# A transformer layer on eight cores: more buffers for x and the |w| sums, forms and first W_out units moved, last FFN slab read in place

### What is the reference?

```python
def attn(x, W_qkv, W_out, b_out):             # per token: 16 heads attend to each other
    q, k, v = split((x @ W_qkv).reshape(b, s, 3, 16, 128))
    w = softmax(einsum('bshd,bsHd->bshH', q, k) / sqrt(128), axis=-1)
    return einsum('bshH,bsHd->bshd', w, v).reshape(b, s, 2048) @ W_out + b_out

def quantize(w):                              # ternary weights
    return clip(round(w / (mean(abs(w)) + 1e-8)), -1, 1)

def ffn(x, w1, w2, w3):                       # 2048 -> 5632 -> 2048
    hidden = sigmoid(x @ quantize(w1).T) * (x @ quantize(w2).T)
    return hidden @ quantize(w3).T

x = x + layernorm(attn(layernorm(x), W_qkv, W_out, b_out))
x = x + layernorm(ffn(layernorm(x), w1, w2, w3))
```

### What does the change do?

- x has eight places instead of two, in the region that Q takes later; the first tile's load stands ahead of the constants, and the W_v loads wait for it.
- The slabs of the |w| sums have eight places up to the 120th (two regions that are free at the time) and two after it; loads are asked for up to six slots ahead, and the sums are spread over other slots: 42, 62, 32 and 40 in the four loops instead of 40, 48, 32 and 56.
- The V gathers of the attention are asked for one slot earlier, the first two of the second half before its loop.
- The first three W_out units run twelve of their sixteen products in the slots ahead of the loop.
- T2's transposes run two slots later; the scaling of w2, the writing of its first slab and the second slab's forms run inside the W_out loop.
- The hidden slab made last is not sent to DRAM; the last stage reads it from `hst`. The first hidden tiles are loaded earlier.

```diff
-GA = {n: n - 24 for n in range(24, 64)}
-GB = {u: 40 + (u - u // 4) for u in range(64) if u % 4 != 3}
-GC = {u: 88 + u // 2 for u in range(0, 64, 2)}
-GD = {k: 120 + k for k in range(56)}
+GA = {n: n - 22 for n in range(22, 64)}
+GB = {u: 42 + i for i, u in enumerate(u for u in range(64) if u not in (32, 63))}
+GC = {u: 104 + u // 2 for u in range(0, 64, 2)}
+GD = {k: 136 + (k + 5) * 5 // 7 for k in range(-5, 51) if (k + 5) * 5 // 7 != (k + 4) * 5 // 7}
...
-    xs = [AT(f"xs{i}", [128, D], F32, 177152 + 8192 * i) for i in range(2)]
+    xs = [AT(f"xs{i}", [128, D], F32, R2 + 8192 * i) for i in range(8)]
-    gsl = [AT(f"gsl{i}", [128, 1024], F32, 201728 + 4096 * i) for i in range(2)]
+    gsl = [[AT(f"gsl{r}{i}", [128, 1024], F32, o + 4096 * i) for i in range(n)] for r, (o, n) in enumerate(((R2, 8), (WR, 8), (201728, 2)))]
+    g_place = lambda q: gsl[0][q % 8] if q < 42 else gsl[1][q % 8] if q < 120 else gsl[2][q % 2]
...
         def sync_prog(e):
+            e.dma_start(out=xs[0][:], in_=x_in[0:128, :]).then_inc(x0_ld[0], 16)
...
             def g_load(q):
-                if q >= 2:
-                    e.wait_ge(g_abs, q - 1)
-                else:
-                    e.wait_ge(b_row, 2)
+                if q == 0:
+                    e.wait_ge(ln_app, 12)
+                elif q == 42:
+                    e.wait_ge(mm, 64)
+                elif q == 120:
+                    e.wait_ge(b_row, 2)
+                if q >= 122:
+                    e.wait_ge(g_abs, q - 1)
+                elif 8 <= q < 120:
+                    e.wait_ge(g_abs, q - 7)
...
             for n in range(64):
                 v_store(n)
-                g_upto(n + 2)
+                g_upto(min(n + 6, 63))
             for u in range(64):
-                g_upto(64 + u + 2)
+                g_upto(64 + u + 6)
             for u in range(64):
-                if u - 1 in SC0:
-                    vg_load(SC0[u - 1])
+                if u in SC0:
+                    vg_load(SC0[u])
+                if u == 60:
+                    vg_load(32)
+                if u == 61:
+                    vg_load(33)
...
             def h_load(t):
...
-            for i in range(2):
-                x_load(i)
+            e.dma_start(out=xs[1][:], in_=x_in[128:256, :]).then_inc(x0_ld[1], 16)
...
-                if s % 2 == 1:
+                if s % 2 == 1 and s < 43:
                     e.wait_ge(f_mul, 4 * w2_units(v + 1))
                     e.dma_start(out=hscr[8 * c:8 * c + 8, :, s // 2, :].rearrange("t p f -> p t f"),
+                if v == 85:
+                    h_load(0)
...
         def gpsimd_prog(e):
             def x_load(i):
-                e.wait_ge(ln_app, i - 1)
+                if i >= 8:
+                    e.wait_ge(ln_app, i - 7)
...
+            e.wait_ge(x0_ld[0], 16)
             for b in range(4):
                 if b == 1:
-                    for i in range(2, 5):
+                    for i in range(2, 8):
                         x_load(i)
                 if b == 2:
-                    for i in range(5, 16):
+                    for i in range(8, 16):
                         x_load(i)
                     e.wait_ge(mm, 24)
...
             for k in range(-PRE, 64):          # ScalarE
-                if k >= 8 and k % 4 < 2:
-                    t2_evict(2 * (k // 4 - 2) + k % 4)
+                if k >= 10 and k % 4 >= 2:
+                    t2_evict(2 * (k // 4 - 2) + k % 4 - 2)
...
-                if k == 59:
+                if k == 55:
                     e.wait_ge(rt_ld, 48)
                     w_round(2, rt)
-                if k == 61:
-                    e.wait_ge(rs_ld, 16)
-                    w_round(3, raw[1])
+                if k == 57:
+                    w_write(2, rt)
+                if k == 60:
+                    e.wait_ge(rt_ld, 64)
+                    w_round(3, rt)
+                if k == 62:
+                    w_write(3, rt)
...
-                if k == 57:                     # VectorE
+                if k == 53:
                     gamma(1, 6)
-                if k == 60:
+                if k == 56:
                     clip(2, rt)
-                if k == 62:
-                    clip(3, raw[1])
+                if k == 61:
+                    clip(3, rt)
+                if k == 63:
+                    forms(1)
...
                 if v == 0:
-                    forms(1)
                     u_make(15)
...
+            def wo_rows(k, h0, h1):             # TensorE
+                i, blk = divmod(k, 4)
+                g = 192 + k
+                if h0 == 0:
+                    bank_free(e, g)
+                    e.wait_ge(a_mx, 4 * i + 4)
+                at = at_tile(i // 8, i % 8)
+                for h in range(h0, h1):
+                    if k == 0 and h % 4 == 0:
+                        e.wait_ge(wo_ld[h // 4], 64)
+                    nc.tensor.matmul(pb[g % 3][:], at[:, 128 * h:128 * h + 128],
+                                     wout[h // 8][:, (h % 8) * D + blk * 512:(h % 8) * D + blk * 512 + 512], start=(h == 0), stop=False)
             for k in range(-PRE, 64):
                 attn_slot(SC1, k, 32)
                 if k < 0:
+                    if 1 - PRE <= k <= 3 - PRE:
+                        wo_rows(k + PRE - 1, 0, 12)
                     continue
-                if k >= 8 and k % 4 < 2:
-                    t2_transpose(2 * (k // 4 - 2) + k % 4)
+                if k >= 10 and k % 4 >= 2:
+                    t2_transpose(2 * (k // 4 - 2) + k % 4 - 2)
...
-                for h in range(16):
...
+                wo_rows(k, 12 if k < 3 else 0, 16)
...
+            hid = lambda t, k: (hb[t % 3][:, 128 * k:128 * k + 128] if k < 42 else
+                                hst[t // 8][:, (t % 8) * 256 + (k - 42) * 128:(t % 8) * 256 + (k - 42) * 128 + 128])
```

More of the change, by code:

```diff
@@ L114, in build_program @@
     uscr = nc.dram_tensor("uscr", [T, D], BF16, kind="Internal")
-    hscr = nc.dram_tensor("hscr", [16, 128, NM, 256], BF16, kind="Internal")
+    hscr = nc.dram_tensor("hscr", [16, 128, NM - 1, 256], BF16, kind="Internal")
     w3q = nc.dram_tensor("w3q", [44, 128, D], F8, kind="Internal")
@@ L171, in build_program @@
     T2 = [AT("T2a", [128, 16384], BF16, R2), AT("T2b", [128, 16384], BF16, R0)]
-    AF_ = [AT("aform0", [128, 7168], BF16, R3), AT("aform1", [128, 7168], BF16, WR)]
+    afa = AT("aform0", [128, 6144], BF16, 197632)
+    afb = AT("aform06", [128, 1024], BF16, 161792)
+    af1 = AT("aform1", [128, 7168], BF16, WR)
+    aform = lambda s, q: af1[:, q * 1024:q * 1024 + 1024] if s % 2 == 0 else afa[:, q * 1024:q * 1024 + 1024] if q < 6 else afb[:]
     S1 = [AT("S1a", [128, 4096], BF16, 166912), AT("S1b", [128, 4096], BF16, R1)]
@@ L181, in build_program @@
     c11 = [AT(f"c11{i}", [128, 512], F32, 157696 + 2048 * i) for i in range(2)]
-    m2s = [AT("m2s0", [128, 512], F32, 161792), AT("m2s1", [128, 512], F32, 199680)]
-    raw = [AT(f"raw{i}", [128, 2048], F32, o) for i, o in enumerate((R3 + 14336, 201728, 175104, 183296))]
-    hst = [AT(f"hst{i}", [128, 2048], BF16, 191488 + 4096 * i) for i in range(2)]
+    m2s = [AT("m2s0", [128, 512], F32, R3 + 12288), AT("m2s1", [128, 512], F32, 195584)]
+    raw = [AT(f"raw{i}", [128, 2048], F32, o) for i, o in enumerate((R3 + 14336, R3, 175104, 183296))]
+    hst = [AT("hst0", [128, 2048], BF16, 191488), AT("hst1", [128, 2048], BF16, R3 + 8192)]
     q8 = AT("q8", [128, D], F8, 209920)
@@ L188, in build_program @@
     w3b = AT("w3b", [128, 28 * D], F8, 0)
-    hb = [AT(f"hb{i}", [128, 5632], BF16, o) for i, o in enumerate((166912, 178176, WR))]
-    ob = [AT(f"ob{i}", [128, D], F32, R3 + 8192 * i) for i in range(2)]
-    uf = [AT(f"uf{i}", [128, D], BF16, R3 + 16384 + 4096 * i) for i in range(2)]
+    hb = [AT(f"hb{i}", [128, 5376], BF16, o) for i, o in enumerate((WR, 166912, 178176))]
+    ob = [AT(f"ob{i}", [128, D], F32, WR + 14336 + 8192 * i) for i in range(2)]
+    uf = [AT(f"uf{i}", [128, D], BF16, 197632 + 4096 * i) for i in range(2)]
     at_tile = lambda c, i: at0[c][:] if i == 0 else QR[c][:, (i - 1) * 2048:i * 2048]
@@ L203, in build_program @@
         x0_ld = [S(f"x0_ld{i}") for i in range(2)]
-        x_ld = [S(f"x_ld{i}") for i in range(2)]
+        x_ld = [S(f"x_ld{i}") for i in range(8)]
         wv_ld = [[S(f"wv_ld{i}{q}") for q in range(4)] for i in range(2)]
         v_st = [S(f"v_st{i}") for i in range(4)]
-        g_ld = [S(f"g_ld{i}") for i in range(2)]
+        g_ld = [S(f"g_ld{i}") for i in range(8)]
+        gc_ld = [S(f"gc_ld{i}") for i in range(2)]
         qk_ld = [S(f"qk_ld{i}") for i in range(3)]
@@ L213, in build_program @@
         rt_ld = S("rt_ld")
-        rs_ld = S("rs_ld")
         raw_ld = [S(f"raw_ld{i}") for i in range(4)]
@@ L333, in g_load @@
                 wi, r = divmod(q, 88)
-                if q >= 2:
+                if q == 0:
[5 more added lines that the diff above has]
+                if q >= 122:
                     e.wait_ge(g_abs, q - 1)
```

(103 more changed lines are left out.)

3 lines of the change are left out of this document (removed).

### What does the profiler show before the change?

The page is one execution under the profiler, slowest core; times in us unless marked ns, Lnnn a source line. Parts: engine busy times, 40 slices in busy tenths (PEclk is TensorE's granted clock), DMA queues, the critical chain, the costliest instruction groups (busy, mean ns, idle before and its releaser), DMA issues.

```text
span 2945.7 us, 38782 instructions; the slowest of 8 cores (2919.0 to 2945.7 us)
## 1 busy us (share of the span) xinstructions
PE 2720.5 (92%) x13088; PEld 1251.6 (42%) x13190; DVE 1284.6 (44%) x1953; ACT 1305.8 (44%) x2083; POOL 157.6 (5%) x274
## 2 busy tenths in 40 slices
PE   3676999999978989799999999999999799999998
PEld 1232444445434444344444444444444344444443
DVE  2330000133546776766666677777776111111111
ACT  1232543245436665457665668787875000000000
POOL 0000000000010000201100000000000000000000
PEclk8788999999989999899999999999999899999997
DMA  6329777766696567246665556666663822222210
GB/s 149 101 78 190 204 184 188 196 169 156 161 171 177 153 179 216 79 170 247 231 224 193 193 188 220 220 211 220 221 214 108 262 73 74 83 83 82 83 63 29
DMA packets 180648, 474.48 MB, mean 161 GB/s; under 512 B 48356, under 2 KB 101604, under 8 KB 149736
## 3 DMA queue, kind: packets, MB, share of 16 engines
q0 software_dynamic: 38304, 253.77, 30.9%
q1 hardware_dynamic: 142152, 218.23, 23.8%
HBM read 462.50 MB, written 68.16 MB: 180 GB/s over the span
## 4 chain that ended last, share of the span: by engine, by line
PE 79%; DMA 8%; DVE 6%; issue 3%; ACT 2%; SPq 0%; DVEq 0%; ACTq 0%; POOLq 0%
PE pb L1274 35%; PE pb L1330 21%; PE pb L1177 15%; PE pb L1210 4%; DMA xs<-x 4%; PE pb L1241 3%; DMA gsl<-w 3%; DVE stats L780 1%; DMA avg<-vscr 1%; DVE ustats L856 1%; ACT ae L580 1%; DVE t L795 1%; DMA hb<-hscr 1%; DVE pb L811 1%; DVE sm L813 0%
## 5 line engine op out<-in xcount | busy, mean ns | idle before, releaser
L1177 PE MATMUL pb<-XT,qkw 128*128 128x512 bf16 x1999 | 448.3, 379 | 2.6
L1330 PE MATMUL pb<-w3b,hb 128*128 128x512 fp8e4 x1792 | 400.4, 386 | 0.0
L1274 PE MATMUL pb<-T2b,aform 128*128 128x512 bf16 x1408 | 320.3, 380 | 6.6 <-DVE S1b L917 5.9
L1274 PE MATMUL pb<-T2a,aform 128*128 128x512 bf16 x1408 | 320.4, 381 | 0.5 <-ACT yb L679 0.5
L545 ACT ACTIVATE sm<-sm 128x1 f32<-128x1 f32 x64 | 19.0, 296 | 677.5 <-DVE sm L1102 517.2
L1210 PE MATMUL pb<-wvb,XT 128*128 128x512 bf16 x1001 | 245.5, 407 | 54.8 <-ACT vst L647 40.0
L1177 PEld LDWEIGHTS pb<-XT,qkw 128*128 128x128 bf16 x2048 | 197.9, 98 | 227.7
L1330 PEld LDWEIGHTS pb<-w3b,hb 128*128 128x128 bf16 x1792 | 177.8, 99 | 219.5 <-issue 34.5
L572 ACT ACTIVATE gsl<-gsl 128x1024 f32<-128x1024 f32 x176 | 185.6, 1054 | 183.0 <-DMA gsl<-w 182.6
L1096 DVE BATCH_NORM_STATS2 stats<-pb 128x6 f32<-128x512 f32 x64 | 40.2, 687 | 502.4 <-PE pb L1330 502.4
L1330 PE MATMUL pb<-w3a,hb 128*128 128x512 fp8e4 x1024 | 230.9, 387 | 15.1 <-DMA hb<-hscr 15.1
(11 more groups left out here) (124 smaller groups left out, 3255.6 us busy)
## 6 DMA issues: line engine op xcount, KB each, us to landing
raw<-w POOLq DMA_DIRECT2D x172, 1024.0 KB, 6.8
gsl<-w SPq DMA_DIRECT2D x176, 512.0 KB, 5.1
qkw<-wqk POOLq DMA_DIRECT2D x32, 1024.0 KB, 10.0
hscr<-hst SPq DMA_DIRECT2D x44, 512.0 KB, 3.5
hb<-hscr SPq DMA_DIRECT2D x16, 1408.0 KB, 6.5
y<-ob SPq DMA_DIRECT2D x32, 512.0 KB, 2.8
xs<-x POOLq DMA_DIRECT2D x14, 1024.0 KB, 5.6
w3q<-q SPq DMA_DIRECT2D x44, 256.0 KB, 3.0
```

What stands on the lines that cost most here:

```text
L1177: op = nc.tensor.matmul(pb[g % 3][:], qkw[jj % 3][:, k * 256 + h * 128:k * 256 + h * 128 + 128], XT[c][:, s * 8192 + k * 512:s * 8192 + k ...
L1274: op = nc.tensor.matmul(pb[b0 + bank][:], buf[:, form * 1024 + k * 128:form * 1024 + k * 128 + 128], mov(k), start=(first and k == 0), sto ...
L1330: op = nc.tensor.matmul(pb[4 * (t % 2) + q][:], hb[t % 3][:, 128 * k:128 * k + 128], w3t(k)[:, 512 * q:512 * q + 512], start=(k == 0), sto ...
```

### What were the times without the change?

| | |
|---|---|
| time, median of three runs | 2959.29 us (2937.35 to 3247.5) |
| profiled execution, its own time | 2947.55 us |
| its span on the slowest core | 2945.7 us |
| TensorE busy | 2720.5 us (92%) |
| VectorE, ScalarE busy | 1284.6 us, 1305.8 us (44% each) |
| granted TensorE clock, mean of core 0 | 0.964 |
| chain that ended last | TensorE 79%, DMA 8%, VectorE 6%, issue 3% |
| moved by DMA | 474.48 MB, mean 161 GB/s |

### What did the forecast say?

TensorE sets the time, so only its waits can be won: 62 + 15 + 10 + 17 + 14 = 118 us, from the profiled 2947.6 to about 2830 us, range 2790 to 2875, with 0.93 for faster.

### What happened to the run time?

Faster: a run takes 3.1% less time than it did.

The changed kernel takes 2853.80 us (median of four runs, 2851.97 to 2855.52) against 2948.32 us before: a ratio of 0.9692 (95% interval 0.9639 to 0.9745). The profiled execution took 2852.14 us, its slowest core 2850.3 us. The ratios, and the medians given for the experiments, leave out runs in which the cores of a die had a lower clock; the run of 3247.5 us before is one, and without it the median before is 2937.35 us and the gain 83.6 us instead of 94.5.

What follows compares the result with a forecast made beforehand.

Steps and rivals of the forecast that it cites:

- 62 us from waits: V products: TensorE's waits for normalized x (51.9 us) and V's evictions (40.0 us) shrink to about 20 and 10 us.
- 15 us from a higher clock: V products: a denser TensorE should also hold a higher clock there, estimated at 15 us more.
- The x term: V products: eight places for x let loads run ahead; of 51.9 us of waits about 20 stay, 32 us won.
- The share of the slabs: V products: eight slab places cut TensorE's 40.0 us of waits for V's evictions to about 10, 30 us won.
- The rival way: First Q and K units: 62 instead of 48 slab loads stall ScalarE's evictions, giving back 70 us: about 2900; same 0.06.
- The 10 us from W_out products moved into the idle stretch: 850 to 900 us, TensorE idle 21.6 us: three units' first twelve products fill 7.8 us; with earlier V gathers, 10 us.
- The 17 us from later T2 transposes and early forms: Overlapping 18.8 us of waits for the normalized tile and 17.7 us idle between 1200 and 1250 us: 17 us won together.
- The 14 us for the hidden slab read in place: Last stage: reading the last slab in place removes the 15.1 us wait for the hidden tile; 14 us won.
- The starting point: The whole kernel's profiled time of 2947.6 us, from which the forecast subtracted its 118 us.
- the two terms around it: Around the W_out loop: 10 us from moved W_out products and earlier V gathers, 17 us from later T2 transposes and early forms.

### Why was the prediction right, and which of its terms were not?

The time fell inside the stated range (2853.80 us in 2790 to 2875), but 24 us above the 2830 us forecast. The main cause of the gain, 83.6 us (2937.35 to 2853.80 us, leaving out the one run before of 3247.5 us), is the eight places for x. With two places put back, and all else as changed, the V products end at 374.8 us instead of 310.8: 64.0 of the 78.7 us that they end earlier than before (389.5 us). With two places a tile could be fetched only when the one two places back had been applied, so each transfer stood in the chain. The step that failed is another: W_out products, moved into an idle stretch to win 10 us, helped to make that stretch and the loop behind it 12.5 us longer (343.0 to 355.5 us).

**The V products: right in sum, wrong in shares.** The prediction took 62 us from waits (32 from x, 30 from V's evictions) and 15 us from a higher clock, 77 us in all; 78.7 were measured, on one core 57.8 us less idle time and 22.3 us shorter matmuls. That the sum fits so well is partly luck, as its terms were off both ways. The x term was undersized: with two places put back 64.0 us are lost, idle time and clock together. The share of the slabs was overrated: with two places for them the V products lose only 8.3 us. And the sum had no term for the first tile, whose load now stands ahead of the constants: VectorE starts on it at 6.7 us instead of 16.4 (core 6), and the first V product starts 10.4 us earlier. (No run took this back alone, and the three don't add up exactly.)

The clock moved as forecast: between 40 and 120 us TensorE was busy for 46.0 us of 80 at a mean granted clock of 0.73 before, and for 64.5 us at 0.96 after; with two places for x put back it was 47.0 us at 0.79. A clock of 0.73 is there a mixture of the two levels, 1.2 GHz (0.50) and 2.4 GHz (1.00). The same stage before shows them unmixed on the same core: 0.50 from 288 to 301 us, where TensorE was busy for 2.8 us of 13, and 1.00 from 302 to 393 us, where it was busy for 90.6 of 91. The Trainium skill says that the default is the lower level, and that activity releases it ("TensorE: Matmul & The Clock Gate", Part 1: The HAM clock gate); these two stretches agree.

TensorE's waits for V's evictions fell from 40.0 to 22.8 us, not to the 10 forecast, because behind the slabs stood another wait, that of ScalarE for the V stores, which SyncE asks for in turn with the slabs (one took 35.5 us to land, where the median store of the whole run took 2.6). ScalarE's waits for transfers in the V products, on core 7 (us, times, longest), before:

```profile
ACT gsl L572 <- DMA gsl<-w: 74.9, 28, 25.7
```

and after:

```profile
ACT vst L669 <- DMA vscr<-vst: 52.6, 12, 23.1
```

With two slab places put back ScalarE waits 82.2 us for slabs again and only 8.0 for stores, and TensorE 26.9 us for the evictions: one wait takes the other's place.

**The rival way, that the slab loads saturate the queues in the first Q and K units and stall ScalarE: half right.** It was priced at 70 us, worked out from no row. The DMA share did rise there from 0.77 to 1.00, but TensorE's stage took 465.9 us against 466.0. The eight slab places are what carries it: with two places and the same 62 sums it takes 508.8 us, as ScalarE waits 188.6 us for slabs. So the slabs' places, which win little where the prediction put them, pay for moving sums into this stage.

**The 10 us from W_out products moved into the idle stretch: the step that failed.** The prediction read 21.6 us of idle TensorE as room for 7.8 us of products, since TensorE was idle. But those products need W_out, which was then still in flight on DMA engines at a share of 1.01, and TensorE works in order: the products waited 7.2 and 10.1 us for their weights, and the attention's next step, whose input was ready at 785.7 us, started behind them at 803.1. The third quarter of W_out, which the moved products end with, is asked for only some 20 us ahead of the last K product, at 759 us, and landed at 801 us. The trace before had a sign of it: there, on the slowest core, the first W_out unit still waited 1.9 us for the last quarter, 33 us after the last K product.

Four |w| sums, put in the same slots, did the like on ScalarE: it waited 14.8 us for slabs between 770 and 860 us with the attention's exps and evictions behind them, and TensorE 7.9 us for one of these evictions. The stretch up to the first finished W_out unit grew from 32.9 to 46.4 us. With the three units whole again the stretch from the last K product to the first FFN product fell by 4.9 us only, with the sums moved out by 4.6 us only, with both by 15.4 us, to 340.1 us against 343.0 before the change. The kernel with both edits takes 2836.76 us, a ratio of 0.9659 to before. What was missed is that an idle slot on an in-order engine is no room when the work put there can't start: then it lengthens the chain that made the slot.

**The 17 us from later T2 transposes and early forms: wrong in size, about 5 us.** The prediction put the waits for normalized tiles and the idle time at the FFN's start together at 17 us. In the kernel with both edits, whose W_out loop has the same units as before, the loop takes 308.0 us against 309.6, and the FFN's first stage, from its first product to its last, 1090.7 against 1093.8. Putting the forms back into the FFN changed the loop by -2.2 us and the FFN's whole first stage by -0.9, no loss. The waits were partly exchanged, as TensorE's waits inside the loop show on core 4 (line, what ended it, us, times, longest), before:

```profile
PE pb L1159 <- DMA avg<-vscr: 9.4, 6, 1.8
PE pb L1189 <- DVE yb L869: 7.5, 10, 3.2
PE pb L1189 <- ACT T2a L609: 6.5, 4, 1.6
PE pb L1195 <- DVE sm L878: 3.7, 1, 3.7
```

and with both edits:

```profile
PE pb L1178 <- DVE awt L857: 7.1, 4, 1.8
PE pb L1224 <- DVE sm L907: 6.5, 1, 6.5
PE pb L1218 <- ACT T2b L632: 3.6, 2, 3.4
PE pb L1218 <- ACT T2a L632: 2.5, 3, 1.8
```

The normalized tiles are no longer waited for in the loop, but the mean of |w2|, now taken four slots earlier, is waited for longer (6.5 us against 3.7). The 11.8 us that the prediction counted in this group lay in the first FFN unit; there, 7.2 us for T2's eviction and 3.6 us for the tile came in their place. That all these waits fell by some 9 us and the stages by only about 5 is left open; no run separates it.

**The 14 us for the hidden slab read in place: right.** The wait of 15.1 us on the slowest core is gone. On the median core the time from the last product of the FFN's first stage to the first of its last stage fell from 14 to 0.2 us; with the 3 us won in the first stage's products that makes its 17.4 us.

**The starting point.** The sum started from the profiled 2947.6 us. On that execution's slowest core the last stage took 624.8 us, at a granted clock of 0.82 between 2850 and 2900 us with TensorE busy throughout; the median core took 609.6 us there. Measured again beside the experiments, the kernel before took 2936.63 and 2935.39 us. So the start was some 10 us too high, for a reason that has nothing to do with the change. By the medians of the stages the change won about 84 us, and the 118 us of the prediction were 34 too many; that the forecast missed by only 24 is luck of the start. The stretch from the last K product to the first FFN product accounts for them: the two terms around it were to win 27 us, but 12.5 us were lost in it and 3 us won in the FFN's products behind it.

### What carries over to other kernels?

Two places for a streamed input make each transfer part of the chain; where the trace shows a chain of transfer, work, transfer, more places can be worth most of a stage's waits (here 64.0 us), and the denser work behind it wins clock besides (0.73 to 0.96). Before moving work into an idle slot, ask whether its operands have landed by then, and when they are asked for: on an in-order engine work that can't start holds up all that stands behind it. When two edits each win less than they should, look in the trace for a second wait on the same chain, and try them together: here 4.9 and 4.6 us apart were 15.4 us together.

### What did the runs show of the hardware?

A DMA share of 1.00 from 400 to 500 us cost TensorE nothing while the loads had eight places ahead of it (busy 99.5 us of 100, as before at a share of 0.79), though single transfers stretched: the 512 KB slabs of the |w| sums asked for there had a median of 22.5 us from issue to landing, against 5.7 us in the same stretch before (core 6). Likewise the 1 MB loads of x had a median of 26.7 us with eight places and 5.8 with two put back: eight places made each transfer longer, and the stage 64.0 us shorter.

The granted clock of two cores fell late in the last stage, with TensorE busy throughout and two other cores of the same die at full clock. Before the change, core 0:

```profile
2850.00:2900.00 50.00, 50.00 (x195) 20.78 (x193) 8.08 (x11) 5.07 (x9) 0.00 (x0) 0.82 0.14 53
```

Core 1 did 195 matmuls in that stretch too, at 0.82; cores 2 and 3 did 234 at a clock of 1.00. From 2855 us on the clock of cores 0 and 1 was 0.81, between the two levels. In the V products before, cores 2 and 3 stood at 0.81 as well, from 205 to 275 us, busy for 69.4 us of 70, while core 0 was at 1.00 from 205 to 238 us. What lowered it isn't shown in either place.
